# A graph network layer: 52 dense blocks and 1480 gathered tiles in place of 48 and 1600

### What does this kernel compute?

```python
h = jnp.maximum(_layernorm(x, axis=-1), 0.0)
xs, xd = h[src], h[dst]
att = sigmoid(xs @ W_att[:d] + xd @ W_att[d:] + b_att)
messages = (xs @ W_msg + b_msg) * att
aggregated = segment_sum(messages, dst, num_segments=num_nodes)
gi, gh = aggregated @ W_ih.T + b_ih, h @ W_hh.T + b_hh
r, z = sigmoid(i_r + h_r), sigmoid(i_z + h_z)
n = tanh(i_n + r * h_n)
h_new = (1.0 - z) * n + z * h
out = x + batchnorm(h_new)      # over the nodes, with gamma and beta
```

### What was edited?

The last 52 blocks of nodes are dense in place of 48, and 1480 tiles are gathered in place of 1600. A unit then holds one block and some 28 tiles, and there are 53 units. There are 26 columns of dense edges to find in place of 24, 13 in each half; so a half is turned in two times four steps in place of two times three. The buffers of this search are laid out anew, with two constant matrices (ones, identity) in tensors of their own, and 384 columns of the sum are cleared at the start in place of 1024, the rest in the first unit as before. The gathered nodes' gate jobs fall from 50 to 46, the dense ones rise from 48 to 52.

```diff
--- before.py
+++ after.py
@@ -17,13 +17,13 @@
 TPC = CHUNK // P
 EPS = 1e-5
 
-BLOCKS = 48
+BLOCKS = 52
 UNITS = BLOCKS + 1
 STEPS_U = 40
 SET = 40
 GROUP = 10
 GROUPS_S = SET // GROUP
-SPARSE = 1600
+SPARSE = 1480
 SETS = SPARSE // SET
 GROUPS = SPARSE // GROUP
 LAST_TILES = 10
@@ -45,7 +45,7 @@
 ROWS_RING = 10
 GATES_RING = 8
 GATES_EARLY = 8
-ZEROED = 1024
+ZEROED = 384
 STEP = 128
 BOUNDED = "node ids: 0 to the number of nodes by their definition, then held at the first dense node"
 
@@ -147,6 +147,9 @@
     QCOLS = -(-BLOCKS * PAIRS_B // P)
     QHALF = -(-QCOLS // 2)
     HALVES = (range(0, QHALF), range(QHALF, QCOLS))
+    TURNS = -(-QHALF // 4)
+    TURNED = 12 + 2 * TURNS
+    ALL_TURNED = TURNED + 2 * TURNS
     QTILES = QCOLS * P
     COARSE = next(r for r in range(30, 0, -1) if TILES % r == 0)
     FINE = TILES // COARSE
@@ -225,12 +228,10 @@
         his = place(QHALF * P)
         zbuf = place(2 * CHUNK).rearrange("p (b t d) -> p b t d", b=2, d=P)
         rel_cols = place(SPARSE)
-        ident = place(P)
         assert spot[0] <= KEY_AT + A_W
         spot[0] = ZEROED
         lo_out = [place(QHALF * P // 2) for _ in range(2)]
         key_out = [place(QHALF * P) for _ in range(2)]
-        ones = place(P)
         b_turned = [place(P, rows) for rows in (B_FIRST, HI - B_FIRST)]
         stats = place(48).rearrange("p (b t s) -> p b t s", b=2, t=TPC)
         mv = place(16).rearrange("p (b t s) -> p b t s", b=2, t=TPC)
@@ -276,6 +277,8 @@
         small = sb("small", [P, 12])
         eps, b_rz, gamma_c, beta_c = small[:, 0:1], small[:, 1:3], small[:, 3:4], small[:, 4:5]
         bad_row, bn_mv, bn = small[:, 5:6], small[:, 6:8], small[:, 8:12]
+        ones = sb("ones", [P, P])[:, :]
+        ident = sb("ident", [P, P])[:, :]
         lane = sb("lane", [P, WIN])
         lane_lo = sb("lane_lo", [P, P, 2], BF16)
         lane_key = sb("lane_key", [P, KEYS], BF16)
@@ -323,7 +326,7 @@
 
         def turn_bank(e):
 
-            return 6 + e % 2 if e < 11 else e % 2 if e < 18 else (AM_BANK, GRU_BANK)[e % 2]
+            return 6 + e % 2 if e < 11 else e % 2 if e < TURNED else (AM_BANK, GRU_BANK)[e % 2]
 
         def gru_sums(w):
             return [ps[:, GRU_BANK, g * P:g * P + w] for g in range(4)]
@@ -534,7 +537,7 @@
 
             def store_dense(half):
                 q = HALVES[half]
-                sp.wait_ge(edges_kept, 18 + 6 * half)
+                sp.wait_ge(edges_kept, (TURNED, ALL_TURNED)[half])
                 sp.dma_start(lo_dram[:, q[0] * P:(q[-1] + 1) * P], lo_out[half].bitcast(BF16)[:, 0:len(q) * P]
                              ).then_inc(dense_stored[half], 16)
                 sp.dma_start(key_dram[:, 2 * q[0] * P:2 * (q[-1] + 1) * P], key_out[half].bitcast(BF16)[:, 0:2 * len(q) * P]
@@ -810,10 +813,10 @@
                     rows = (B_FIRST, HI - B_FIRST)[e - 10]
                     nc.scalar.copy(b_turned[e - 10], ps[0:rows, bank, 0:P]).then_inc(edges_kept, 1)
                 else:
-                    half, g = (e - 12) // 6, (e - 12) % 3
+                    half, g = (e - 12) // (2 * TURNS), (e - 12) % TURNS
                     n = min(4, len(HALVES[half]) - 4 * g)
                     cols = slice(4 * g * P, (4 * g + n) * P)
-                    if (e - 12) % 6 < 3:
+                    if (e - 12) % (2 * TURNS) < TURNS:
                         nc.scalar.copy(lo_out[half].bitcast(BF16)[:, cols], ps[:, bank, 0:n * P]).then_inc(edges_kept, 1)
                     else:
                         nc.scalar.copy(key_out[half].bitcast(BF16).rearrange("e (t w) -> e t w", w=2)[:, cols, :],
@@ -907,7 +910,7 @@
             for h in range(HI):
                 if h == HI // 2:
                     cast_lo(0)
-                    for e in range(12, 18):
+                    for e in range(12, TURNED):
                         keep_edges(e)
                 if h == HI - 10:
                     for i in range(2):
@@ -917,7 +920,7 @@
                     gate(GATES_EARLY - 1 - (HI - 1 - h) // 6)
             last.then_inc(gates_dense, 1)
             cast_lo(1)
-            for e in range(18, 24):
+            for e in range(TURNED, ALL_TURNED):
                 keep_edges(e)
 
             for u in range(UNITS):
@@ -1256,7 +1259,7 @@
                         nc.vector.tensor_copy(bad_all[:, :], ps[0:1, 7, 0:1]).then_inc(bad_known, 1)
                     if u == 0 and STEPS_U - 8 <= s < STEPS_U:
                         if s == STEPS_U - 8:
-                            dve.wait_ge(edges_kept, 24)
+                            dve.wait_ge(edges_kept, ALL_TURNED)
                             for half in range(2):
                                 dve.wait_ge(dense_stored[half], 32)
                                 dve.wait_ge(scores_stored[half], 16)
@@ -1367,8 +1370,8 @@
                     pe.wait_ge(rows_done, -(-hs.stop // TPC))
                     last = nc.tensor.transpose(ps[0:hs.stop - hs.start, bank, 0:P], m_all[:, hs, ROW], ident[:, :])
                 else:
-                    half, g = (e - 12) // 6, (e - 12) % 3
-                    low = (e - 12) % 6 < 3
+                    half, g = (e - 12) // (2 * TURNS), (e - 12) % TURNS
+                    low = (e - 12) % (2 * TURNS) < TURNS
                     pe.wait_ge(lo_cast if low else key_made, half + 1)
                     rows = near[half] if low else wins[half]
                     for i in range(min(4, len(HALVES[half]) - 4 * g)):
@@ -1404,10 +1407,10 @@
                     turn_edges(c - 5)
                 if c == 19:
                     turn_edges(10)
-            for e in range(11, 18):
+            for e in range(11, TURNED):
                 turn_edges(e)
             pe.wait_ge(b_rz_made, 1)
-            pe.wait_ge(edges_kept, 18)
+            pe.wait_ge(edges_kept, TURNED)
 
 
             def scatter(t):
@@ -1471,11 +1474,11 @@
                     k = job_at(u, s, GRU_AT)
                     if k is not None:
                         gru(k)
-                    if u == 0 and 2 <= s < 8:
-                        turn_edges(s + 16)
-                    if u == 0 and s == 9:
+                    if u == 0 and 2 <= s < 2 + 2 * TURNS:
+                        turn_edges(s - 2 + TURNED)
+                    if u == 0 and s == 12:
                         pe.wait_ge(bad_counted, 1)
-                        pe.wait_ge(edges_kept, 24)
+                        pe.wait_ge(edges_kept, ALL_TURNED)
                         nc.tensor.matmul(ps[:, 7, 0:1], ones, bad_row[:, :], start=True, stop=True).then_inc(bad_summed, 1)
             pe.wait_ge(bad_known, 1)
             for k in range(len(JOB_AT), len(JOBS)):
```

### What does the profiler show before the change?

The page is one execution under the profiler, slowest core; times in us unless marked ns, Lnnn a source line. Parts: engine busy times, 40 slices in busy tenths (PEclk is TensorE's granted clock), DMA queues, the critical chain, the costliest instruction groups (busy, mean ns, idle before and its releaser), DMA issues.

```text
span 2363.1 us, 52153 instructions
## 1 busy us (share of the span) xinstructions
PE 2065.2 (87%) x17348; PEld 1968.0 (83%) x17348; DVE 1959.8 (83%) x4410; ACT 1940.6 (82%) x6704; POOL 1758.0 (74%) x1713
## 2 busy tenths in 40 slices
PE   3527999999999999999999899999999999999987
PEld 2526988988988889889988888988988888898976
DVE  5958888888888888888888888888888888888874
ACT  2378988888889889888888888889888888888933
POOL 4777777777777777777777777777777777777770
PEclk8856999999999999999999999999999999999998
DMA  8943222222222232222232222232222222222245
GB/s 160 272 113 75 59 62 61 59 62 61 61 61 64 59 62 62 59 61 62 59 63 64 58 64 60 59 63 61 59 62 62 61 63 61 59 62 62 59 120 205
DMA packets 175040, 178.53 MB, mean 76 GB/s; under 512 B 85953, under 2 KB 137203, under 8 KB 174643
## 3 DMA queue, kind: packets, MB, share of 16 engines
q0 software_dynamic: 54272, 112.04, 21.9%
q1 hardware_dynamic: 114121, 60.96, 10.3%
q10 hardware_dynamic: 6378, 2.18, 0.7%
HBM read 148.71 MB, written 26.33 MB: 74 GB/s over the span
## 4 chain that ended last, share of the span: by engine, by line
PE 31%; ACT 18%; POOL 17%; DMA 14%; issue 9%; DVE 9%; ACTq 1%; DVEq 0%; POOLq 0%
PE ps L1433 17%; POOL row_ring L763 15%; DMA row_ring<-node_table,set_idx 14%; ACT big L892 13%; PE ps L1418 6%; ACT gate_ring L888 4%; PE ps L1428 4%; DVE big L1184 3%; POOL big L754 2%; DVE gate_ring L1168 1%; PE ps L1439 1%; PE ps L1440 1%; DVE big L1111 1%; PE ps L1441 1%; PE ps L1442 1%
## 5 line engine op out<-in xcount | busy, mean ns | idle before, releaser
L763 POOL DMA_INDIRECT row_ring<-node_table,set_idx x1600 | 1654.1, 1034 | 491.6 <-issue 366.9
L892 ACT ACTIVATE big<-set_score,big 128x128 f32<-128x128 f32 x4704 | 1516.3, 388 | 44.0 <-PE ps L1433 43.5
L1433 PE MATMUL ps<-big 128*128 128x128 f32 x9408 | 1394.6, 285 | 0.0
L1433 PEld LDWEIGHTS ps<-big 128*128 128x128 f32 x9408 | 1198.2, 195 | 0.1
L1418 PE MATMUL ps<-gate_ring,row_ring 128*128 128x64 f32 x3200 | 609.1, 273 | 163.2 <-DVE gate_ring L1168 158.0
L1184 DVE TENSOR_TENSOR big<-ps,big 128x784 f32<-128x784 f32 x768 | 742.2, 966 | 2.6 <-PE ps L1428 1.7
L888 ACT ACTIVATE gate_ring<-set_win,row_ring 128x64 f32<-128x64 f32 x1600 | 537.8, 338 | 240.8 <-DMA row_ring<-node_table,set_idx 217.1
L1418 PEld LDWEIGHTS ps<-gate_ring,row_ring 128*128 128x128 f32 x3200 | 501.3, 197 | 241.5 <-DVE gate_ring L1168 221.6
L1168 DVE SCALAR_TENSOR_TENSOR gate_ring<-lane,set_rel,gate_ring 128x64 f32<-128x64 f32 x1600 | 450.8, 282 | 302.1 <-ACT gate_ring L888 293.0
L1428 PE MATMUL ps<-key_hot,lo_hot 128*128 128x196 bf16 x3072 | 400.8, 254 | 29.1 <-DVE key_hot L1154 17.9
L1154 DVE TENSOR_TENSOR key_hot<-lane_key,set_key 128x1568 bf16<-128x1568 bf16 x384 | 371.9, 968 | 0.0
(11 more groups left out here) (124 smaller groups left out, 925.6 us busy)
## 6 DMA issues: line engine op xcount, KB each, us to landing
row_ring<-node_table,set_idx POOLq DMA_INDIRECT x1600
big<-in_x_dram SPq DMA_DIRECT2D x48, 256.0 KB, 6.0
h_blk<-hT_spill SPq DMA_DIRECT2D x97, 64.0 KB
node_table<-big SPq DMA_DIRECT2D x24, 258.0 KB
hT_spill<-big SPq DMA_DIRECT2D x24, 256.0 KB, 5.9
out_dram<-big SPq DMA_DIRECT2D x24, 256.0 KB
set_win<-dst_scores SPq DMA_DIRECT2D x160, 32.0 KB
set_score<-dst_scores SPq DMA_DIRECT2D x48, 64.0 KB, 3.0
```

The source lines that it names most:

```text
L763: nc.gpsimd.indirect_dma_start(row_ring[:, t % ROWS_RING, :], None, table, bass.IndirectOffsetOnAxis(ap=set_idx[:, t // SET % 2, t % SET:t ...
L892: return nc.scalar.activation(a_buf[b % 2][:, h, :], set_score[:, b % 2, :], ACT.Sigmoid, bias=m_all[:, h, D:ROW])
L1433: return nc.tensor.matmul(ps[:, AM_BANK, 0:P], m_all[:, h, 0:D], a_buf[b % 2][:, h, :], start=h == 0, stop=h == HI - 1)
```

### How fast was the old version?

| what | before |
|---|---|
| median of 3 | 2362.34 us (2354.43 to 2366.69) |
| profiled execution | 2365.22 us, span 2363.1 us |
| busy TensorE matmul / weight load | 2065.2 us (87%) / 1968.0 us (83%) |
| busy VectorE / ScalarE / GpSimd | 1959.8 (83%) / 1940.6 (82%) / 1758.0 us (74%) |
| chain that ended last | PE 31%, ACT 18%, POOL 17%, DMA 14%, issue 9%, DVE 9% |
| DMA | 178.53 MB, mean 76 GB/s, about 60 GB/s in the loop |

### Did it help?

New time over old: 0.9704, so faster.

The kernel after takes 2289.74 us (2286.76 to 2294.16, 8 runs), the kernel before in the same comparison 2360.3 us: a ratio of 0.9704, 95% interval 0.9689 to 0.9719.

A forecast was written before the change was run, and what follows sets the result against it. GpSimd's gathers paced the loop before, and TensorE was to become the bound after. From 2362 us, 30 us saved in the loop and 8 us added in the opening gave 2340 us, range 2300 to 2385 us.

The forecast's parts named there:

- GpSimd's floor: Block-sum loop: GpSimd needs about 1.26 us a tile, 41.8 us a unit before, falling to 35.7 us after.
- waits for a free slot: Loop before: GpSimd waits for a free ring slot only 89 us of 1600 us; this wait disappears after.
- TensorE's need: Loop: 40.8 us busy a unit, less 1.4 us for 4.9 fewer tiles, gives 39.4 us; filled to 98%, 40.3 us.
- The handing over between engines: Loop, counter-case: ordered handovers keep TensorE at 92 to 94%, unit 42.2 us, kernel about 2435 us; chance of slower 0.20.
- The loop's saving: Block-sum loop: 52 units take 2096 us where 48 take 2126 us, so 30 us saved.
- the granted clock: Loop: a fuller TensorE may keep more of its granted clock, 0.96 before; no time was given for it.
- The opening: Before the loop: eight more indirect gathers, about 1.26 us each, and one column more per half add 8 us.
- the ending: After the loop: with 98 gate jobs as before, it stays unchanged.

### Why was the prediction wrong?

**The direction and the mechanism were right.** The forecast said that GpSimd's gathers paced the loop and that with fewer tiles in a unit TensorE would become the bound. With every fifth gather of the kernel before replaced by clearing the ring slot, and all other engines' work kept, the kernel went from 2353.52 to 2154.32 us; with a ring of 16 rows in place of 10 it took 2351.31 us, so it was the rate of gathers that counted, not the room for them. With every fifth gather taken out of the kernel after, it took 2287.1 us against 2289.74 us. The gathers bound the kernel before and do not bound the kernel after. That is the main cause of the gain: the stretch of the block sums went from 2109.6 to 1997.3 us, 112.3 us less, though it holds four blocks more.

**GpSimd's floor was read too low, without harm.** The forecast took 1.26 us a tile as its floor and 89 us as waits for a free slot. The gap before a gather is 0.305 us on average, named TensorE or not, and a ring of 16 leaves these "waits" at 90.5 us. GpSimd was at its limit at 1.338 us a tile. For the kernel after this means 28.3 x 1.338 = 37.8 us of gathers in a unit of 38.3 us: off the path, as thinning them showed, but by little.

**The step that failed: TensorE's need was taken from its busy time in a kernel that starved it.** The forecast took 40.8 us of TensorE time in the 44.3 us of a unit as work, took off 1.4 us for 4.9 tiles, and came to a need of 39.4 us and, filled to 98%, a unit of 40.3 us (39.4 / 0.98 is 40.2; the slip adds 5 us to its loop). The same work took 38.6 us of busy time a unit once every fifth gather was taken out of the kernel before: 2.2 us of the 40.8 us were no work. From there to the kernel after, with 4.9 tiles fewer, it is 37.1 us, so the 1.4 us for the tiles were well sized (1.5 us). TensorE is filled to 97%, and the unit takes 38.3 us. The handing over between engines, which the forecast feared as holding TensorE at 92 to 94%, costs less than that. The loop's saving was 112 us where 30 us were forecast: 52 units of 2.0 us less than forecast are 104 us, of which 82 us show, since the block sums of the kernel before took 2109.6 us and not 48 x 44.3 = 2126 us, and those of the kernel after 1997.3 us and not 52 x 38.3 = 1992 us.

**Where the 2.2 us came from can be seen in part.** The forecast named the granted clock and left it out of the sum. These are stretches of 10 us of the kernel before (columns: stretch, length, busy time of TensorE matmul, of its weight loads, VectorE, ScalarE and GpSimd with instructions, granted clock, DMA share, GB/s):

```profile
850.00:860.00 10.00, 9.24 (x80) 8.64 (x80) 8.34 (x16) 9.51 (x33) 7.87 (x8) 1.00 0.27 59
860.00:870.00 10.00, 7.43 (x52) 7.12 (x52) 6.18 (x13) 7.33 (x27) 7.56 (x9) 0.78 0.33 66
870.00:880.00 10.00, 10.00 (x87) 9.96 (x85) 7.25 (x17) 8.78 (x32) 7.76 (x8) 0.88 0.26 58
880.00:890.00 10.00, 9.25 (x86) 8.98 (x85) 9.86 (x24) 8.48 (x31) 7.66 (x8) 1.00 0.35 68
```

TensorE stood idle for 2.6 us, the granted clock averaged 0.78 in that stretch and 0.88 in the next, so it was at its lower level of 1.2 GHz for part of both, and in the second TensorE was busy all the time for 87 matmuls, where 9.25 us held 86 later. The idle time was the wait for a late gather. These rows of the same stretch (start us, us; in brackets the idle time before) are ScalarE's first step on the late rows, six matmuls of the block sums before the pause, the first sum of the late tile, and six matmuls of the block sums behind it:

```profile
865.76 0.35 ACT L888 ACTIVATE gate_ring<-set_win,row_ring 128x64 f32<-128x64 f32 x1 [2.50 <-DMA row_ring<-node_table,set_idx]
```

```profile
861.33 0.86 PE L1433 MATMUL ps<-big 128*128 128x128 f32 x6
...
866.48 0.69 PE L1418 MATMUL ps<-gate_ring,row_ring 128*128 128x64 f32 x2 [2.57 <-DVE gate_ring L1168]
...
867.61 1.54 PE L1433 MATMUL ps<-big 128*128 128x128 f32 x6
```

So this late gather was paid for twice: as 2.57 us of idle time, and as slower work behind it that counts as busy (1.54 us for what had taken 0.86 us). From 500 to 2100 us the granted clock was 0.97 before and 1.00 after; 3% of a unit of 44.3 us gives an estimate of at most 1.3 us of the 2.2 us. How the rest divides was not measured: matmul ends are modelled, and a matmul that is held up may count as busy.

**The opening was undersized: 8 us were added, 32.7 us were measured.** The forecast counted eight more searches, two more turns and longer preparation. They cost little: 3.6 us were left once the loads of the gathered edges were cut into 64 and 10 rows, and the kernel then took 2262.2 us in place of 2289.74 us. What the forecast had missed is a side effect of 1480 tiles: the edges are loaded as 74 rows in place of 80. The next load on ScalarE's queue then took 21.33 us to issue in place of 5.22 us, and ScalarE's first square root started at 47.62 us in place of 22.42 us. These are the rows of the queue that carries the two loads, from 18 to 24 us (packets, MB, the time that its packets took as a share of 16 DMA engines), for the kernel before, the kernel after, and the kernel after with the loads cut:

```profile
q10 hardware_dynamic: 285, 0.66, 42.0%
```

```profile
q10 hardware_dynamic: 157, 0.17, 8.8%
```

```profile
q10 hardware_dynamic: 350, 1.16, 85.7%
```

With 74 rows the loads took the time of 1.4 of the 16 engines (8.8%) and moved 0.17 MB; with 80 rows they took that of 6.7 engines and moved 0.66 MB, and cut into 64 and 10 rows that of 13.7 engines and 1.16 MB.

The Trainium skill, page "DMA: Bandwidth & Descriptors", section "Why a DMA increments its semaphore by 16 and not by 1", says that a transfer runs on the largest number of engines, up to 16, that divides the slowest dimension of its source and of its destination; by that rule 80 and 64 rows run on 16 engines, 10 rows on 10, and 74 rows on 2. The runs agree with it: 1.4 engines' time with 74 rows, 6.7 with 80, and the loss gone with 64 and 10. No row here shows the engines one by one.

**The two misses partly cancelled.** The loop gained 82 us more than forecast and the opening lost 25 us more; with the ending's 1.5 us that is the step from the forecast of 2340 us to some 2285 us, the span of the profiled execution.

**What stays open.** In the kernel after TensorE is busy 97% and ScalarE 96% of the loop, and the chain of waits gives ScalarE 53% and TensorE 18%. Which of the two would have to be relieved first was not tried. GpSimd spends 1.356 us on a tile in the kernel after and 1.338 us in the kernel before, with the same gap between gathers; why a gather is a little longer there was not looked into.

### What carries over to other kernels?

Before trading one engine's work for another's, take the receiving engine's need from a run in which it is not starved: its busy time in a starved loop can hold slow clock and held-up work, here 2.2 of 40.8 us. The cheap experiment is to thin out the supplier's work and keep everybody else's; here one run told both who set the pace and what the receiver truly needs. And when a size changes, look at what else is shaped by it: 74 rows in place of 80 in two loads cost 29 of the 112 us that the loop had gained.

### What did the runs show of the hardware?

- Two loads of 74 rows (740 KB each) held the issue of the next two small loads on the same queue for 21.33 and 9.56 us; two loads of 80 rows (800 KB each) held them for 5.22 and 0.53 us, and the 74 rows cut into 64 and 10 for 0.69 and 0.50 us.
- An indirect gather of 128 rows on GpSimd took 0.947 us at the median, 1.03 us on average in the loop before, and was followed by a gap of 0.305 us that a ring of 16 slots did not shorten; the profile put a quarter of that gap down to TensorE (89.0 of 364.7 us).
- After TensorE had waited 2.57 us for a late row, six matmuls took 1.54 us where six before the wait took 0.86 us; its granted clock averaged 0.78 in that stretch of 10 us and 0.88 in the next, although it was then busy without a break. In the kernel after, where ScalarE waited only 0.8 us for rows from 500 to 2100 us, the mean clock over that time was 1.00.
- From 18 to 24 us the queue that carries the two loads took 8.8% of the 16 DMA engines' time with 74 rows, 42.0% with 80 rows, and 85.7% with 64 and 10 rows.
